# Layer 3 attention: sums of the folded exponentials and their reciprocals, two chunks per instruction

## The chip, the cores and the metric

One Trainium2 chip, 8 cores. Every core runs the same program on its own 2 of the 16 batch elements. The metric is the device time of the slowest core in microseconds (us), the median of several executions.

## What is computed

Four layers, each a cross attention over a context of 1500 keys and a feed-forward part, both gated into the tokens `x` (56 tokens of width 128 per batch element). The change touches only the attention of layer 3. It has 16 heads and attends to two sets of 1500 keys and values made from the same context; its softmax runs over the 56 queries, not over the keys:

```python
Q_ = _split_heads(Qp)
K_ = jnp.concatenate([_split_heads(K1p), _split_heads(K2p)], axis=1)
V_ = jnp.concatenate([_split_heads(V1p), _split_heads(V2p)], axis=1)
scores = jnp.einsum('bqd,bkd->bqk', Q_, K_) / np.sqrt(DIM).astype(np.float32)
A = jax.nn.softmax(scores, axis=1)
out = Q_ + jnp.einsum('bqk,bkd->bqd', A, V_)
```

So each key has, per head, a largest score, a sum of exponentials and a reciprocal of it, and the kernel multiplies the reciprocal into that key's row of values instead of into the probabilities.

## The kernel before

`layer3_attention` works on 48 chunks of 125 keys: 2 batch elements (24 chunks each) x 2 sets of keys x 12 chunks. A chunk's scores lie in PSUM as 125 keys (partitions) x 16 heads x 56 queries = 896 columns. Five engines each run a loop over steps m of their own instruction stream, bound to each other by counting semaphores; the lags (`TURN_LAG`, `FOLD_LAG` and so on) say how many steps behind the scores of chunk m a stage works. For one chunk:

- TensorE: `scores` (L2558, 8 products) into one of 3 PSUM slots; `turn` (L2582) transposes the negated largest scores; `subtract` (L2591) adds them to the scores; `weigh` (L2605, 8 records) multiplies the scaled values with the exponentials. Its order in a step is scores(m), keys and values of the next set where due, turn(m-1), weigh(m-8), subtract(m-1). scores(m) waits until the exponential of chunk m-3 has been taken.
- VectorE: `largest` (L2660, a maximum over 896 columns into 16), `high` and `low` (L2668, L2673: the negated maximum in two bf16 parts, `low` waits for `high`, `high` for `largest`), `total` (L2679, the sum over 448 folded columns) and `invert` (L2685, the reciprocal of 16 sums). In step m it issues largest(m), invert(m-5), high(m), low(m), total(m-4).
- ScalarE: `move_turned` (L2630) of chunk m-1, then `exp` (L2638) of chunk m-1, and the moves and roundings of the next set's keys (L2381, L2392).
- GpSimd: `fold` (L2723, adds the two halves of the queries, 896 to 448 columns) of chunk m-3, then `scale` (L2733, values times reciprocals) of chunk m-6, then the rests of the next set's keys (L2399).

The keys and values of the next set (12 chunks, in 3 pieces) are made between the steps, by the lists `KEYS_AT` and `VALUES_AT`. VectorE moves the values out of PSUM in `move_values` (L2417), at the start of its steps 6, 8, 10 (set 1), 18, 20, 22 (set 2) and 30, 32, 34 (set 3). The first piece of sets 2 and 3 overwrites values that `scale` still reads, so it waits for the last `scale` of the set before last:

```python
if piece == 0 and n >= SETS3:

    v.wait_ge(C.vs_ready, CHUNKS * (n - 1))
```

that is for scale(11) at step 18 and for scale(23) at step 30. After 24 chunks `extract` (L2690, L2693, L2695) takes the sums of a batch element out of PSUM: at VectorE's step 32 for the first, after the loop for the second. The buffers are rings: 9 chunks of exponentials, scaled values, sums and reciprocals (`RING`), 4 of folded exponentials (`FOLD_RING`); fold(m) waits for total(m-4).

## Time and profile before

| | us |
|---|---|
| median of 3 executions | 588.38 (586.61 to 589.93) |
| the profiled execution's own time | 579.48 |
| its span, slowest core (core 3) | 577.7 |
| spans of the 8 cores | 569.6 to 577.7 |
| VectorE busy in the span | 387.4 (67%) |
| TensorE busy in the span | 403.2 (70%) |
| chunks of layer 3: first L2660 to last L2660 | 432.8 to 546.0 |

The profile is one execution on the slowest core. Its time is 1.8 us above its span and 8.9 us under the median of the other executions. A row of the timeline gives the start of an instruction from the start of the span, its duration, the engine, the line, out<-in, the count, and in brackets how long the engine sat idle before it and what released it; a gap too small to be listed has no bracket. On VectorE the next instruction can start before the one ahead of it has ended, so the distance from start to start says what an instruction costs the engine, not its duration.

### The profile page before, as it was taken

Reading aid. Unit: us, or ns where it says so; the run is one execution under the profiler, and the core shown is the slowest. Engines: PE = TensorE matmul, PEld = TensorE weight load, DVE = VectorE, ACT = ScalarE, POOL = GpSimd, SP = SyncE. Lnnn points to the kernel's source line nnn. Section 1 sums busy time; section 2 is a strip of 40 time slices with the busy share of each in tenths; the row PEclk is TensorE's granted clock in tenths of the full one; section 3 lists DMA queues with packets and bytes.
Section 4 is the critical chain, followed back from the end, with each engine's and each line's share of the span. In section 5 each row is a group of like instructions: output and inputs, shape, how many; then the busy total and the mean of one; then the engine's idle time right before and its main releaser. Section 6 shows DMA issues by size and latency. Waiting matters only on the chain. (4 is left out here: it accounts for less than half of the span.)

```text
span 577.7 us, 10171 instructions; the slowest of 8 cores (569.6 to 577.7 us)
## 1 busy us (share of the span) xinstructions
PE 403.2 (70%) x3785; PEld 267.6 (46%) x3785; DVE 387.4 (67%) x961; ACT 280.0 (48%) x470; POOL 211.3 (37%) x211
## 2 busy tenths in 40 slices
PE   4796979985415887975826589973646768787733
PEld 1553665663213564754823367851443435353311
DVE  2722683675665897774569968646436879899955
ACT  1744442422422876863432459655335565655521
POOL 9020360720000421400009901006805879787820
PEclk9878695675555898895955789995669999999976
DMA  8600038084001053074972000004260716060000
GB/s 225 160 1 2 1 78 163 6 176 136 1 1 54 2 136 79 1 152 152 272 193 61 0 3 23 2 1 167 49 154 1 185 30 161 1 161 2 3 0 4
DMA packets 13500, 43.32 MB, mean 75 GB/s; under 512 B 1806, under 2 KB 2046, under 8 KB 13452
## 3 DMA queue, kind: packets, MB, share of 16 engines
q1 hardware_dynamic: 13452, 42.68, 28.9%
q8 instruction: 30, 0.49, 0.4%
q14 instruction: 18, 0.15, 0.1%
HBM read 23.61 MB, written 0.06 MB: 41 GB/s over the span
## 5 line engine op out<-in xcount | busy, mean ns | idle before, releaser
L2660 DVE TENSOR_REDUCE ps<-ps 125x16 f32<-125x896 f32 x48 | 52.5, 1093 | 14.0 <-PE ps L2558 13.8
L2638 ACT ACTIVATE probs<-ps 125x896 f32<-125x896 f32 x48 | 44.0, 917 | 30.9 <-PE ps L2591 30.9
L2723 POOL TENSOR_TENSOR folded<-probs 125x448 f32<-125x448 f32 x48 | 54.4, 1135 | 2.6 <-ACT probs L2638 1.6
L2591 PE MATMUL ps<-own_head,minus_top_T 128*128 128x448 bf16 x96 | 26.5, 358 | 17.4 <-ACT minus_top_T L2630 17.4
L773 POOL TENSOR_TENSOR scores<-scores,inverse 128x448 f32<-128x448 f32 x16 | 16.3, 1018 | 57.4 <-DVE inverse L729 57.3
L1652 ACT ACTIVATE parts_region<-parts_region,xn_T 112x1500 f32<-112x1500 f32 x16 | 24.8, 1548 | 20.2 <-DVE xn_T L1732 20.1
L1726 DVE CUSTOM_DVE_ANT_0 l1a_logits<-ps,l1a_mask 112x1000 f32<-112x1000 f32 (+1 forms) x32 | 28.7, 934 | 8.0 <-PE ps L1550 7.8
L1550 PE MATMUL ps<-k_rows,l2a_q_blocks 128*112 128x500 bf16 x48 | 22.2, 462 | 16.3 <-DVE xn_T L1726 13.7
L1286 POOL TENSOR_SCALAR tok_tmp<-scratch 128x500 f32<-128x500 f32 x6 | 3.6, 602 | 79.3 <-ACT scratch L1185 79.3
L1652 ACT ACTIVATE l1a_logits<-l1a_logits,xn_T 112x1500 f32<-112x1500 f32 x16 | 24.8, 1550 | 15.2 <-DVE xn_T L1732 15.1
L2679 DVE TENSOR_REDUCE sums<-folded 125x16 f32<-125x448 f32 x48 | 29.1, 605 | 0.3 <-POOL folded L2723 0.3
L383 ACT ACT_TABLE_LOAD x17 | 21.8, 1283 | 15.2 <-PEq L1519 10.9
L2558 PE MATMUL ps<-q_blocks,k_rows 128*128 128x112 bf16 x384 | 26.7, 213 | 3.4 <-PEq L2490 1.8
L528 PE MATMUL ps<-ctx,l0a_pack 128*32 128x320 f32 x256 | 22.3, 511 | 9.6 <-DMA ctx<-in_ctx 8.2
L2558 PEld LDWEIGHTS ps<-q_blocks,k_rows 128*128 128x128 bf16 x384 | 23.4, 98 | 12.2 <-DMA k_rows<-k_parts 2.0
L1726 DVE CUSTOM_DVE_ANT_0 parts_region<-ps,l2a_fside,l2a_row_floor 112x1000 f32<-112x1000 f32 x16 | 20.1, 1259 | 12.9 <-PE ps L1552 12.6
L1667 ACT ACTIVATE l1a_probs_T<-ps 125x448 f32<-125x448 f32 x48 | 22.9, 542 | 11.9 <-PE ps L1565 11.8
L2605 PE MATMUL ps<-probs,v_scaled 125*32 125x224 f32 x384 | 27.6, 361 | 1.3 <-POOL v_scaled L2733 1.3
L665 ACT ACTIVATE scores<-scores 128x448 f32<-128x448 f32 x16 | 9.2, 576 | 38.8 <-DVE scores L719 38.8
L370 PE MATMUL ps<-const_pack,scratch 112*128 112x112 f32 x22 | 6.2, 398 | 29.5 <-DVE scratch L338 26.9
L1667 ACT ACTIVATE l2a_probs_T<-ps 125x448 f32<-125x448 f32 x48 | 22.9, 543 | 7.9 <-PE ps L1565 7.9
L1565 PEld LDWEIGHTS ps<-const_pack,parts_region 112*125 112x125 f32 x192 | 25.2, 202 | 2.8 <-issue 1.3
(400 smaller groups left out, 1115.2 us busy)
## 6 DMA issues: line engine op xcount, KB each, us to landing
k_rows<-parts_region SPq DMA_DIRECT2D x24, 375.0 KB, 7.1
k_rows<-k_parts SPq DMA_DIRECT2D x24, 375.0 KB, 5.9
l2a_fside<-in_fside SPq DMA_DIRECT2D x8, 656.2 KB, 20.3
parts_region<-in_ctxT SPq DMA_DIRECT2D x4, 750.0 KB, 6.4
experts<-in_experts SPq DMA_DIRECT2D x6, 384.0 KB, 5.2
ctx<-in_ctxT SPq DMA_DIRECT2D x2, 750.0 KB, 7.6
l1a_mask<-in_mask SPq DMA_DIRECT2D x2, 656.2 KB, 15.6
l2a_mask<-in_mask SPq DMA_DIRECT2D x2, 656.2 KB, 7.0
```

The source lines that it names most:

```text
L528: ins = pe.matmul(ps[STRIP_ROWS * j:STRIP_ROWS * (j + 1), fill_banks(n) + c, 0:cols], wt[:, at:at + STRIP_ROWS], src[:, j * cols:(j + 1) * ...
L1565: ins = pe.transpose(ps[0:CH, T_BANK + g, j * TP:(j + 1) * TP], lg[:, t % 4, c * CH:(c + 1) * CH], k.ident[0:TP, 0:TP])
L1652: act.activation(lg[:, t % 4, :], lg[:, t % 4, :], ACT.Exp, bias=neg[:, u, t:t + 1], accum_out=sums[:, u, t:t + 1]).then_inc(p_ready, 1)
L1667: act.activation(pT[:, t // 2 % 2, g * GT:(g + n) * GT, t % 2 * TP:(t % 2 + 1) * TP].rearrange("p (g j) n -> p g j n", g=n), ps[0:CH, T_BA ...
L1726: v.tensor_tensor_reduce(by_bank(lg[:, t % 4, part_keys(i)], i), score_banks(i), by_bank(add[:, part_keys(i)], i), 1.0, low[:, u:u + 1] if ...
L2558: return pe.matmul(slot_banks(m)[:, t // (HT // 2), at * TP:(at + 1) * TP], C.kx[:, n % SETS3, t, c * CH:c * CH + 128], qx[:, b, t, :], st ...
L2591: ins = pe.matmul(heads(slot_banks(m)[:, a, :]), minus_T[:, m % SLOTS_S].rearrange("p a n -> p (a n)"), own_head[:, a * HEADS // 2:(a + 1) ...
L2605: ins = pe.matmul(ps[32 * g:32 * g + 32, O_BANK, 0:GQ], vs[:, m % RING, 32 * g:32 * g + 32], pr[:, m % RING, g * GQ:(g + 1) * GQ], start=( ...
L2638: act.activation(pr[:, m % RING, :].rearrange("p (a n) -> p a n", a=2), slot_banks(m)[0:CH], ACT.Exp).then_inc(exped, 1)
L2660: v.tensor_reduce(top(m).rearrange("p (a h) -> p a h", a=2), slot_banks(m)[0:CH].rearrange("p a (h q) -> p a h q", q=S), X, ALU.max).then_ ...
L2679: v.tensor_reduce(sums[:, m % RING, :], folded[:, m % FOLD_RING, :].rearrange("p (h q) -> p h q", h=HEADS), X, ALU.add).then_inc(sum_done, 1)
L2723: pool.tensor_tensor(folded[:, m % FOLD_RING, :].rearrange("p (h q) -> p h q", h=HEADS), z[:, :, 0:S // 2], z[:, :, S // 2:S], ALU.add).th ...
```

## The change

`total` takes two chunks in one instruction (2 x 448 columns into 2 x 16 sums) and `invert` two chunks (32 sums). Both are issued at the end of every second step, `invert` right behind the `total` whose result it waits for. They start at step 5 with chunks 0 and 1, so total(m-5, m-4) is issued in every odd step m, and an even step has neither. `INV_LAG` is gone; GpSimd's `scale` moves from chunk m-6 to chunk m-7 (`SCALE_LAG`), TensorE's `weigh` from chunk m-8 to m-9 (`PV_LAG`), `extract` of the first batch element from step 32 to 33. The rings grow from 9 to 10 chunks, since a pair must not straddle the end of one. `FOLD_RING` stays at 4, `move_values` stays at its steps and keeps its wait.

```diff
--- before.py
+++ after.py
@@ -2460,9 +2460,9 @@
     sem = lambda n: k.sem("l3a_" + n)
     HQ = HEADS * S
     PER, TOTAL = SETS3 * CHUNKS, B * SETS3 * CHUNKS
-    RING, FOLD_RING, SLOTS_S, SLOTS_P = 9, 4, 2, 3
-
-    TURN_LAG, SHIFT_LAG, FOLD_LAG, SUM_LAG, INV_LAG, SCALE_LAG, PV_LAG = 1, 1, 3, 4, 5, 6, 8
+    RING, FOLD_RING, SLOTS_S, SLOTS_P, SUM_RING = 10, 4, 2, 3, 10
+
+    TURN_LAG, SHIFT_LAG, FOLD_LAG, SUM_LAG, SCALE_LAG, PV_LAG = 1, 1, 3, 5, 7, 9
 
     S_BANK, O_BANK = 0, 7
     Q_BANK = 2
@@ -2475,7 +2475,7 @@
     pr = k.sb("probs3", [CH, RING, HQ], scope=scope)
     folded = k.sb("folded3", [CH, FOLD_RING, HQ // 2], scope=scope)
     vs = k.sb("v3_scaled", [CH, RING, D], scope=scope)
-    sums, rinv = (k.sb(n, [CH, RING, HEADS], scope=scope) for n in ("sums3", "rinv3"))
+    sums, rinv = (k.sb(n, [CH, SUM_RING, HEADS], scope=scope) for n in ("sums3", "rinv3"))
     minus = k.sb("minus_top3", [CH, FOLD_RING, 2 * HEADS], BF16, scope=scope)
     ext = k.sb("extract3", [128, 4, S], scope=scope)
     red = k.sb("extract3_sum", [128, S], scope=scope)
@@ -2675,14 +2675,16 @@
 
             def total(m):
 
-                v.wait_ge(fold_done, m + 1)
-                v.tensor_reduce(sums[:, m % RING, :], folded[:, m % FOLD_RING, :].rearrange("p (h q) -> p h q", h=HEADS),
-                                X, ALU.add).then_inc(sum_done, 1)
+                v.wait_ge(fold_done, m + 2)
+                v.tensor_reduce(sums[:, m % SUM_RING:m % SUM_RING + 2, :],
+                                folded[:, m % FOLD_RING:m % FOLD_RING + 2, :].rearrange("p z (h q) -> p z h q", h=HEADS),
+                                X, ALU.add).then_inc(sum_done, 2)
 
             def invert(m):
 
-                v.wait_ge(sum_done, m + 1)
-                v.reciprocal(rinv[:, m % RING, :], sums[:, m % RING, :]).then_inc(rinv_ready, 1)
+                v.wait_ge(sum_done, m + 2)
+                v.reciprocal(rinv[:, m % SUM_RING:m % SUM_RING + 2, :],
+                             sums[:, m % SUM_RING:m % SUM_RING + 2, :]).then_inc(rinv_ready, 2)
 
             def extract(b):
 
@@ -2694,7 +2696,7 @@
                 v.wait_ge(o_done, 2 * b + 2)
                 v.tensor_tensor(k.attT[:, b * S:(b + 1) * S], red[:], qT[:, b * S:(b + 1) * S], ALU.add).then_inc(att_moved, 1)
 
-            for m in range(TOTAL + INV_LAG):
+            for m in range(TOTAL + SUM_LAG):
                 if m % PER == PV_LAG and m > PER:
                     extract(m // PER - 1)
                 for n, piece in pieces_at(VALUES_AT, m, 1):
@@ -2703,13 +2705,12 @@
                     largest(m)
                 if m == 0:
                     C.move_values(v, 0, 2)
-                if m >= INV_LAG:
-                    invert(m - INV_LAG)
                 if m < TOTAL:
                     high(m)
                     low(m)
-                if SUM_LAG <= m < TOTAL + SUM_LAG:
+                if m >= SUM_LAG and (m - SUM_LAG) % 2 == 0:
                     total(m - SUM_LAG)
+                    invert(m - SUM_LAG)
             extract(B - 1)
 
         @block.gpsimd
@@ -2731,7 +2732,7 @@
                 pool.wait_ge(rinv_ready, m + 1)
                 by_head = lambda z: z.rearrange("p (h e) -> p h e", e=HD)
                 pool.tensor_tensor(by_head(vs[:, m % RING, :]), by_head(C.val[:, n % SETS3, c, :]),
-                                   rinv[:, m % RING, :].unsqueeze(2).to_broadcast([CH, HEADS, HD]),
+                                   rinv[:, m % SUM_RING, :].unsqueeze(2).to_broadcast([CH, HEADS, HD]),
                                    ALU.mult).then_inc(C.vs_ready, 1)
 
             for m in range(TOTAL + SCALE_LAG):
```

VectorE, the middle of the loop before, from one `low` to the `total` of the next step:

```order
L2673 SCALAR_TENSOR_TENSOR minus_top<-ps,minus_top 125x16
L2679 TENSOR_REDUCE sums<-folded 125x16
L2660 TENSOR_REDUCE ps<-ps 125x16
L2685 RECIPROCAL rinv<-sums 125x16
L2668 TENSOR_SCALAR minus_top<-ps 125x16
L2673 SCALAR_TENSOR_TENSOR minus_top<-ps,minus_top 125x16
L2679 TENSOR_REDUCE sums<-folded 125x16
```

The same place in the changed kernel, around a move of values:

```order
L2679 TENSOR_REDUCE sums<-folded 125x32
L2686 RECIPROCAL rinv<-sums 125x32
L2417 TENSOR_TENSOR v<-ps,l3a_pack 125x512
L2660 TENSOR_REDUCE ps<-ps 125x16
L2668 TENSOR_SCALAR minus_top<-ps 125x16
L2673 SCALAR_TENSOR_TENSOR minus_top<-ps,minus_top 125x16
L2660 TENSOR_REDUCE ps<-ps 125x16
L2668 TENSOR_SCALAR minus_top<-ps 125x16
L2673 SCALAR_TENSOR_TENSOR minus_top<-ps,minus_top 125x16
L2679 TENSOR_REDUCE sums<-folded 125x32
L2686 RECIPROCAL rinv<-sums 125x32
```

The reciprocal has left the place between the maximum and `high` and stands behind the sum it needs; a move of values stands in a step without a sum.

GpSimd at the start of the loop, before (`k_rest`, `k_parts`: the rests of the next set's keys):

```order
L2399 TENSOR_TENSOR k_rest<-k_T,k_parts 128x500
L2723 TENSOR_TENSOR folded<-probs 125x448 x2
L2399 TENSOR_TENSOR k_rest<-k_T,k_parts 128x500
L2399 TENSOR_TENSOR k_parts<-k_rest,k_parts 128x500
L2723 TENSOR_TENSOR folded<-probs 125x448 x2
L2733 TENSOR_TENSOR v_scaled<-v,rinv 125x128
```

And now:

```order
L2399 TENSOR_TENSOR k_parts<-k_rest,k_parts 128x500
L2724 TENSOR_TENSOR folded<-probs 125x448 x2
L2399 TENSOR_TENSOR k_rest<-k_T,k_parts 128x500
L2399 TENSOR_TENSOR k_parts<-k_rest,k_parts 128x500
L2724 TENSOR_TENSOR folded<-probs 125x448
L2734 TENSOR_TENSOR v_scaled<-v,rinv 125x128
```

The first `scale` stood behind the 4th fold and stands behind the 5th, and so with every later one: scale(11) stood behind fold(14) and now stands behind fold(15).

## Rows read from the trace of the kernel before

**Rows 1.** The page of the profile: its first line.

```profile
span 577.7 us, 10171 instructions; the slowest of 8 cores (569.6 to 577.7 us)
```

**Rows 2.** Groups of instructions, 432 to 556 us: count, busy, mean ns, idle before.

```profile
L2660 DVE TENSOR_REDUCE ps<-ps 125x16 f32<-125x896 f32 x48 | 52.5, 1093 | 14.0 <-PE ps L2558 13.8
...
L2679 DVE TENSOR_REDUCE sums<-folded 125x16 f32<-125x448 f32 x48 | 29.1, 605 | 0.3 <-POOL folded L2723 0.3
...
L2685 DVE RECIPROCAL rinv<-sums 125x16 f32<-125x16 f32 x48 | 11.7, 244 | 0.2
```

**Rows 3.** Timeline of VectorE (DVE), one step of the late chunks.

```profile
530.45 1.09 DVE L2660 TENSOR_REDUCE ps<-ps 125x16 f32<-125x896 f32 x1
531.44 0.24 DVE L2685 RECIPROCAL rinv<-sums 125x16 f32<-125x16 f32 x1
531.60 0.14 DVE L2668 TENSOR_SCALAR minus_top<-ps 125x16 bf16<-125x16 f32 x1
531.78 0.17 DVE L2673 SCALAR_TENSOR_TENSOR minus_top<-ps,minus_top 125x16 bf16<-125x16 f32 x1
531.87 0.61 DVE L2679 TENSOR_REDUCE sums<-folded 125x16 f32<-125x448 f32 x1
532.40 1.09 DVE L2660 TENSOR_REDUCE ps<-ps 125x16 f32<-125x896 f32 x1
```

**Rows 4.** Timeline of VectorE, step 4, which has no reciprocal yet.

```profile
442.61 1.10 DVE L2660 TENSOR_REDUCE ps<-ps 125x16 f32<-125x896 f32 x1 [1.25 <-PE ps L2558]
443.75 0.17 DVE L2668 TENSOR_SCALAR minus_top<-ps 125x16 bf16<-125x16 f32 x1
443.95 0.17 DVE L2673 SCALAR_TENSOR_TENSOR minus_top<-ps,minus_top 125x16 bf16<-125x16 f32 x1
444.05 0.61 DVE L2679 TENSOR_REDUCE sums<-folded 125x16 f32<-125x448 f32 x1
```

**Rows 5.** Timeline of VectorE after the last maximum, the reciprocal behind its sum.

```profile
547.47 0.61 DVE L2679 TENSOR_REDUCE sums<-folded 125x16 f32<-125x448 f32 x1
548.12 0.25 DVE L2685 RECIPROCAL rinv<-sums 125x16 f32<-125x16 f32 x1
548.28 0.56 DVE L2679 TENSOR_REDUCE sums<-folded 125x16 f32<-125x448 f32 x1
```

**Rows 6.** Groups of instructions of the whole span, other lines of VectorE.

```profile
L952 DVE TENSOR_REDUCE hidden_max<-hidden 88x1 f32<-88x896 f32 x4 | 4.2, 1072 | 0.0
...
L2177 DVE RECIPROCAL slot_wsum<-slot_wsum 128x128 f32<-128x128 f32 x1 | 1.0, 953 | 0.0
```

**Rows 7.** Timeline of VectorE, chunks 12 and 17, two value moves, a low.

```profile
465.61 1.10 DVE L2660 TENSOR_REDUCE ps<-ps 125x16 f32<-125x896 f32 x1 [2.12 <-PE ps L2558]
...
478.06 1.10 DVE L2660 TENSOR_REDUCE ps<-ps 125x16 f32<-125x896 f32 x1 [0.68 <-PE ps L2558]
...
480.23 0.69 DVE L2417 TENSOR_TENSOR v<-ps,l3a_pack 125x512 f32<-125x512 f32 x1
...
491.17 0.17 DVE L2673 SCALAR_TENSOR_TENSOR minus_top<-ps,minus_top 125x16 bf16<-125x16 f32 x1
...
509.02 0.69 DVE L2417 TENSOR_TENSOR v<-ps,l3a_pack 125x512 f32<-125x512 f32 x1
```

**Rows 8.** Timeline of GpSimd (POOL): scale(11), scale(12), scale(24), the last four.

```profile
479.72 0.41 POOL L2733 TENSOR_TENSOR v_scaled<-v,rinv 125x128 f32<-125x128 f32 x1
...
481.18 0.41 POOL L2733 TENSOR_TENSOR v_scaled<-v,rinv 125x128 f32<-125x128 f32 x1
...
509.98 0.41 POOL L2733 TENSOR_TENSOR v_scaled<-v,rinv 125x128 f32<-125x128 f32 x1
...
550.87 1.50 POOL L2733 TENSOR_TENSOR v_scaled<-v,rinv 125x128 f32<-125x128 f32 x4
```

**Rows 9.** Timeline of ScalarE (ACT): the copy of turned maxima of two chunks.

```profile
492.37 0.25 ACT L2630 ACTIVATE minus_top_T<-ps 32x128 bf16<-32x128 f32 x1
...
532.28 0.27 ACT L2630 ACTIVATE minus_top_T<-ps 32x128 bf16<-32x128 f32 x1
```

## The prediction

> **What bounds the kernel now.** I read the page for the scale [rows 1], then the groups of instructions of the stage. VectorE's maximum (L2660) runs 48 times and has 14.0 us of idle time before it, nearly all spent waiting for TensorE's scores [rows 2]; the list of waits puts that on 16 of the 48 steps. In the rest VectorE waits for nobody. The timeline shows such a step [rows 3]: from maximum to maximum 532.40 - 530.45 = 1.95 us, without a gap, and from chunk 30 to 47 VectorE has no gap either. So the stage has two kinds of stretch: steps paced by VectorE (1.95 us) and steps paced by the chain ScalarE, TensorE, scores (about 2.7 us: the 1.95 and an idle of 0.68, as ahead of maximum 17 [rows 7]), while the next set of keys is made. Only in the first kind does VectorE's own work count.
>
> **The VectorE work of a pair of chunks.** What counts is the distance from start to start. Before, [rows 3]: maximum to reciprocal 0.99, reciprocal to `high` 0.16, `high` to `low` 0.18, `low` to sum 0.09, sum to next maximum 0.53; 1.95 per chunk, 3.90 per pair.
>
> The reciprocal is almost free there. The maximum ends at 531.54, the reciprocal had started at 531.44, and `high`, which needs the maximum, starts at 531.60, 0.06 after its end. In a step without reciprocal [rows 4] `high` starts 0.04 after the end (442.61 + 1.10 = 443.71, 443.75): 1.14 from start to start where it was 1.15. `high` to `low` is then 0.20, `low` to what follows 0.09 to 0.10.
>
> - Step without sum (even): 1.14 + 0.20 + 0.09 = 1.43.
> - Step with sum (odd): 1.14 + 0.20 + 0.10 to the sum. A reciprocal that waits for its sum starts 0.65 after the sum's start for 448 columns (547.47 to 548.12) [rows 5]. Another 448 columns add 0.47: a reduction of 896 columns out of SBUF takes 1.072 [rows 6], against 0.605 for 448 [rows 2]. So 1.12. The reciprocal lets the next instruction go after 0.16 when it has 16 columns (548.12 to 548.28) [rows 5]. Its time goes with the columns: 953 ns for 128 [rows 6], 244 for 16 [rows 2], 6.3 ns a column, so 16 more cost 0.10, and the distance is 0.26. Together 2.82.
>
> The pair takes 4.25 instead of 3.90, **0.35 more**, though busy time falls: two sums and two reciprocals were 1.70 busy, the new ones 1.07 + 0.345 = 1.42. The reciprocal loses its cover (+0.26), its wait for the sum exposes the sum's end (+0.06), and small changes make the rest. Bounds for the sum's and reciprocal's distances: at best 1.00 and 0.16 (second half streamed, wait hidden, 32 columns like 16), a pair of 4.03, +0.13; at worst twice a single sum to its reciprocal, 1.30 and 0.32, +0.59. I take the middle, since each part has a row of its own.
>
> **The waits that move.** At step 18 the move of values waits for scale(11), which ends at 479.72 + 0.41 = 480.13 [rows 8]; the move starts 0.10 later, at 480.23 [rows 7]. The last `scale` of the set already ends this wait today. Now one more fold stands ahead of scale(11), so it takes the place of scale(12), 481.18 [rows 8], and the move starts 1.46 later. GpSimd cannot run ahead there: its rests of keys are released by ScalarE's roundings, which the change does not touch. VectorE itself would be there at 478.06 + 2.82 = 480.88, and the wait ends at 481.69: 0.8 us idle. Queued behind it on VectorE are the move and maximum 18, and TensorE's next piece of values waits for the move. The second place, step 30, is the same: scale(23) ended 0.1 ahead of the move at 509.02 [rows 7], and its new place is that of scale(24), 509.98 [rows 8], less 0.41 and one fold; again +1.46 against the pace of ScalarE and GpSimd.
>
> **The sum.**
>
> - Chunks 0 to 17: 0. The excess of 0.35 per pair falls between chunks 7 and 12 and is covered by VectorE's wait of 2.12 before maximum 12, where new key rows come in [rows 7]; in chunks 13 to 17 the pair has 5.4 us of time for 4.25 of work. With that cover gone the excess would be about 1.
> - Step 18: +1.46. Chunks 18 to 22, two pairs: +0.70, so chunk 22 is late by 2.16.
> - Here ScalarE's chain takes over. Its copy of chunk 22 starts at 492.37 [rows 9], 1.20 after `low` starts (491.17) [rows 7]; where nothing else is in the way it is 0.50 (531.78 to 532.28) [rows 3, 9]. So 0.70 of slack goes, and 1.46 passes on to chunks 23 to 29, which go at ScalarE's pace.
> - Step 30: +1.46, now 2.92.
> - Chunks 30 to 47, all VectorE's: 9 steps of 1.43 and 8 of 2.82 are 35.4, where 17 x 1.95 are 33.2: +2.3 (the moves and `extract` are in both). Now 5.2.
> - End: nothing runs beside it. The last sum is longer by 0.47 and the last reciprocal by 0.10 behind the last fold, and `scale` of chunk 46 now waits as well as that of 47; one costs (1.50 - 0.41) / 3 = 0.36 [rows 8]. That is 0.93, of which TensorE's last products had some slack; between 0.4 and 0.9, I take 0.65.
>
> Together **+5.9 us**. On the profiled execution's own 579.48 that is 585.4; it lies 8.9 under the median of the runs shown, 588.38, and the difference is carried over to the median: **594.3**. The DMAs, TensorE's and ScalarE's work and the number of columns are unchanged: nothing. The larger rings cost no time. `weigh` one step later costs nothing in the loop, since it waits for `scale` only and its result is read once per 24 chunks. `extract` at step 33 blocks VectorE as it did at 32: nothing either way.
>
> **Rivals.** A difference under 0.5% (2.9 us) can't be told from none in this kernel.
>
> 1. *Busy time is what counts*: faster. The pair sheds 1.70 - 1.42 = 0.28 us, or 0.38 if 32 columns cost a reciprocal no more than 16, in the 11 or so pairs that VectorE paces: -3.1 to -4.2 us, 584 to 585, if GpSimd also has scale(11) and scale(23) ready in time. For it: VectorE is the pacing engine and 48 instructions go. Against it: the reciprocal starts before the maximum ends [rows 3], so its duration is not on the path today. It decides once a waiting reciprocal starts less than 1.0 after a two-chunk sum. 8%.
> 2. *An instruction costs its start distance and its wait nothing*: `high` 1.00 behind the maximum, then 0.18 and 0.09; with the sum another 1.00 and 0.26; a pair of 3.80, -0.10 each, -1.1 in all. With 0.65 at the end and no longer wait at the moves: 588, no difference. Against it: the 0.65 to the waiting reciprocal [rows 5] beside the 0.53 to an unrelated maximum [rows 3]. 7%. The Trainium skill has this rule: "VectorE: DVE Perf Modes", section "Rules for kernel authors", says to minimize the count of operations and not of semaphores, since the flush between two operations comes anyway. By that rule the time is the 588 of this rival; the rows of this case disagree by 0.12 us per wait.
> 3. *Part of it is hidden*: GpSimd gets scale(11) and scale(23) done when VectorE arrives (-1.6 in all), and the distances are near their lower end (+0.13 a pair, -2): +2 to +3 us, 590.5 to 591.5. For it: both moves fall short by only 0.1 today, and a shift in GpSimd's pace could win that back. 17%.
> 4. *More than this*: the alternation of 1.43 and 2.82 starves TensorE or ScalarE in their turn, since the PSUM slots are only three. Each of the 9 late pairs then loses another 0.3: +8.5, 597. Against it: the pair gives TensorE and ScalarE 4.25 for what they do today in 3.90 with no gap on VectorE [rows 3]. 6%.
>
> **The numbers.** The forecast has 62%, and its own range from the two bounds (10.5 paced pairs, -0.22 or +0.24 each) is 592 to 596.8. To leave out no more than 2 in 10 the range takes in most of rival 3 and part of 4: 589.8 to 597. Faster by over 0.5%: 8%, rival 1. Within: rival 2, half of rival 3, and the lowest edge of the forecast with the spread of the medians, 19%. Slower: 73%.
>
> **What would show it.** In the profile after: L2679 at about 1.07 us and L2686 at about 0.345, 24 of each; the reciprocal 1.1 behind its sum; maxima alternating by 1.43 and 2.82 from chunk 34 on; a gap of about 0.8 before the moves of steps 18 and 30, released by GpSimd's L2734; the last maximum about 5.2 later from the first than before. I am wrong if the two distances add up to 3.9 or less, if those gaps are missing, or if VectorE's idle time shows that scores come late in the late chunks.

## The result and the profile after

The changed kernel takes 591.81 us (median of 20 runs, 585.75 to 595.45); the kernel before 585.71 (20 runs, the three shown before the change among them). The medians differ by 6.1 us. The ratio, here and below, leaves out executions in which one half of the chip ran slowed at a lower clock or which took over 1.5% more than the kernel's fastest, so it can differ from that of the medians: it is 1.0133, 95% interval 1.0102 to 1.0163, slower by 7.8 us, between 6.0 and 9.5. The forecast was slower by 5.9 us, 1.0%, and 594.3 us in all; the kernel before came out 2.7 us under the 588.38 on which that total stood. The profiled execution's own time is 591.79, its span 590.0 on core 1.

The page after: its first line, and the groups of the two lines that wait more or less than before (columns as in rows 2).

```profile
span 590.0 us, 10170 instructions; the slowest of 8 cores (583.7 to 590.0 us)
...
L2660 DVE TENSOR_REDUCE ps<-ps 125x16 f32<-125x896 f32 x48 | 51.8, 1078 | 14.6 <-PE ps L2558 14.6
L2724 POOL TENSOR_TENSOR folded<-probs 125x448 f32<-125x448 f32 x48 | 54.4, 1136 | 16.7 <-DVE sums L2679 13.5
```

The maximum is nearly as in [rows 2]. New is 13.5 us in which GpSimd's fold waits for VectorE's sums. I had no term for it.

Core 1 is not the core to compare: TensorE ran at its lower level there for part of chunks 3 to 7, as it does on some cores in the kernel before (experiment 1). Core 2 was at full clock in this stage until after chunk 34. The two new groups there:

```profile
L2679 DVE TENSOR_REDUCE sums<-folded 125x32 f32<-125x896 f32 x24 | 25.8, 1073 | 1.0 <-POOL folded L2724 1.0
...
L2686 DVE RECIPROCAL rinv<-sums 125x32 f32<-125x32 f32 x24 | 8.5, 353 | 2.5
```

And the timeline of VectorE in late chunks, where [rows 3] stood before:

```profile
538.33 1.09 DVE L2660 TENSOR_REDUCE ps<-ps 125x16 f32<-125x896 f32 x1
...
539.75 1.07 DVE L2679 TENSOR_REDUCE sums<-folded 125x32 f32<-125x896 f32 x1
540.93 0.35 DVE L2686 RECIPROCAL rinv<-sums 125x32 f32<-125x32 f32 x1
541.20 1.03 DVE L2660 TENSOR_REDUCE ps<-ps 125x16 f32<-125x896 f32 x1
542.27 0.17 DVE L2668 TENSOR_SCALAR minus_top<-ps 125x16 bf16<-125x16 f32 x1
...
542.57 1.09 DVE L2660 TENSOR_REDUCE ps<-ps 125x16 f32<-125x896 f32 x1
```

From 538.33 to 541.20 is the odd step, 2.87; from there to 542.57 the even one, 1.37; together 4.24 to 4.25. No idle time is noted in these rows, yet the pair is longer than the 3.90 of before although less of it is busy; only the group of the reciprocals has idle time ahead of it, 2.5 us or 0.10 each: the reciprocal starts 0.11 after its sum has ended. The reciprocal starts 1.18 behind its sum, and the next maximum 0.27 behind the reciprocal.

The moves of values at steps 18 and 30, same core, with the reciprocal ahead of the first:

```profile
481.03 0.35 DVE L2686 RECIPROCAL rinv<-sums 125x32 f32<-125x32 f32 x1
482.05 0.69 DVE L2417 TENSOR_TENSOR v<-ps,l3a_pack 125x512 f32<-125x512 f32 x1 [0.67 <-POOL v_scaled L2734]
...
512.39 0.69 DVE L2417 TENSOR_TENSOR v<-ps,l3a_pack 125x512 f32<-125x512 f32 x1 [0.68 <-POOL v_scaled L2734]
```

Both wait 0.67 or 0.68 for GpSimd's `scale`; those of before [rows 7] started at once.

The start of a maximum, counted from maximum 0, in the kernel before (core 6) and in the change (core 2), shows where the time goes. The last line is from the last maximum to the span's end.

| chunk | before | after | difference so far | forecast |
|---|---|---|---|---|
| 17 | 45.46 | 45.44 | 0.0 | 0 |
| 18 | 48.24 | 49.68 | +1.4 | +1.46 |
| 22 | 57.23 | 59.36 | +2.1 | +2.16 |
| 29 | 74.26 | 75.77 | +1.5 | +1.46 |
| 30 | 77.04 | 80.02 | +3.0 | +2.92 |
| 34 | 88.09 | 90.83 | +2.7 | +3.6 |
| 47 | 113.44 | 118.07 | +4.6 | +5.2 |
| to the end | 31.70 | 33.05 | +1.35 more | +0.65 more |

The sum is +6.0 where I had +5.9. Three of its parts were not what I had written: from 30 to 34 the change is faster than forecast, from 34 on it is slower (27.24 against 25.35, +1.89, for a forecast of +1.6), and the end grows by twice what I had put down.

**The end.** VectorE after the last maximum, core 2:

```profile
551.05 1.09 DVE L2660 TENSOR_REDUCE ps<-ps 125x16 f32<-125x896 f32 x1
...
556.40 1.09 DVE L2679 TENSOR_REDUCE sums<-folded 125x32 f32<-125x896 f32 x1 [0.99 <-POOL folded L2724]
557.59 0.35 DVE L2686 RECIPROCAL rinv<-sums 125x32 f32<-125x32 f32 x1
559.51 0.39 DVE L2692 TENSOR_TENSOR extract<-ps,const_pack 128x224 f32<-128x224 f32 x1 [1.57 <-PE ps L2605]
```

and GpSimd in the same stretch:

```profile
553.70 1.15 POOL L2724 TENSOR_TENSOR folded<-probs 125x448 f32<-125x448 f32 x1 [1.28 <-DVE sums L2679]
...
555.16 1.13 POOL L2724 TENSOR_TENSOR folded<-probs 125x448 f32<-125x448 f32 x1
556.25 1.14 POOL L2734 TENSOR_TENSOR v_scaled<-v,rinv 125x128 f32<-125x128 f32 x3
558.02 0.77 POOL L2734 TENSOR_TENSOR v_scaled<-v,rinv 125x128 f32<-125x128 f32 x2 [0.63 <-DVE rinv L2686]
```

The last sum starts 5.35 after the last maximum, its reciprocal 1.19 later, `extract` 1.92 after that: 8.46. The kernel before, on its core 3:

```profile
546.05 1.09 DVE L2660 TENSOR_REDUCE ps<-ps 125x16 f32<-125x896 f32 x1
...
550.95 0.62 DVE L2679 TENSOR_REDUCE sums<-folded 125x16 f32<-125x448 f32 x1 [0.28 <-POOL folded L2723]
551.60 0.25 DVE L2685 RECIPROCAL rinv<-sums 125x16 f32<-125x16 f32 x1
553.12 0.39 DVE L2690 TENSOR_TENSOR extract<-ps,const_pack 128x224 f32<-128x224 f32 x1 [1.26 <-PE ps L2605]
```

There it is 4.90, 0.65 and 1.52: 7.07. So +0.45 ahead of the last sum, +0.54 for the sum, +0.40 for the two scales.

**The clock.** Stretches of 6 us on core 2 of the change (busy time of the engines with counts, then TensorE's granted clock, DMA share, GB/s):

```profile
515.00:521.00 6.00, 5.26 (x62) 3.21 (x58) 5.69 (x13) 2.54 (x6) 4.27 (x6) 1.00 0.64 135
521.00:527.00 6.00, 3.33 (x38) 1.40 (x35) 5.69 (x13) 2.18 (x4) 2.96 (x4) 0.89 0.00 0
527.00:533.00 6.00, 5.56 (x68) 2.97 (x66) 5.38 (x11) 3.46 (x7) 3.51 (x5) 0.83 0.01 3
```

The granted clock is 0.89 and 0.83 in two stretches and 1.00 around them, a mixture of the full 2.4 GHz and the half, 1.2. TensorE's timeline in it:

```profile
522.55 0.55 PE L2591 MATMUL ps<-own_head,minus_top_T 128*128 128x448 bf16 x2
525.37 0.20 PE L2582 MATMUL ps<-ident,minus_top 125*32 125x64 bf16 x1 [1.88 <-DVE minus_top L2673]
...
526.13 0.93 PE L2591 MATMUL ps<-own_head,minus_top_T 128*128 128x448 bf16 x2
```

After 1.88 us without work the same two products take 0.93 instead of 0.55. From chunk 36 to 40 it is 8.85 us on this core where two pairs at 4.25 are 8.5: the spell costs 0.36 there, which is what the stretch from 34 on has too much. All eight cores of this profile have it, those of the kernel before none; from chunk 34 to 47 they take 27.0 to 28.0 us, where a core of the same kernel without the spell (experiment 8) takes 26.9, so it costs them 0.1 to 1.2.

### The profile page after: what moved, and what is told of

Read it like the earlier page. It is cut to its first block and busy times, and to the rows that moved or that the text cites. A ratio compares the mean times of both kernels' runs of the same rounds, so it can differ in the third digit from the quotient of the medians.

```text
span 590.0 us, 10170 instructions; the slowest of 8 cores (583.7 to 590.0 us)
## 1 busy us (share of the span) xinstructions
PE 410.6 (70%) x3785; PEld 272.6 (46%) x3785; DVE 389.8 (66%) x913; ACT 279.5 (47%) x470; POOL 210.9 (36%) x211
## 5 line engine op out<-in xcount | busy, mean ns | idle before, releaser
L2724 POOL TENSOR_TENSOR folded<-probs 125x448 f32<-125x448 f32 x48 | 54.4, 1136 | 16.7 <-DVE sums L2679 13.5
L2591 PE MATMUL ps<-own_head,minus_top_T 128*128 128x448 bf16 x96 | 28.4, 380 | 19.1 <-ACT minus_top_T L2630 19.0
L2558 PEld LDWEIGHTS ps<-q_blocks,k_rows 128*128 128x128 bf16 x384 | 25.0, 103 | 12.1 <-issue 4.1
L2558 PE MATMUL ps<-q_blocks,k_rows 128*128 128x112 bf16 x384 | 28.4, 220 | 1.9 <-PEq L2490 1.8
L1565 PEld LDWEIGHTS ps<-const_pack,parts_region 112*125 112x125 f32 x192 | 27.3, 216 | 2.9 <-issue 1.5
L370 PE MATMUL ps<-const_pack,scratch 112*128 112x112 f32 x22 | 6.7, 431 | 29.5 <-DVE scratch L338 26.9
L1565 PE MATMUL ps<-const_pack,parts_region 112*125 112x112 f32 x192 | 27.2, 299 | 0.0
```

Source lines behind the costliest of these rows:

```text
L1565: ins = pe.transpose(ps[0:CH, T_BANK + g, j * TP:(j + 1) * TP], lg[:, t % 4, c * CH:(c + 1) * CH], k.ident[0:TP, 0:TP])
L2558: return pe.matmul(slot_banks(m)[:, t // (HT // 2), at * TP:(at + 1) * TP], C.kx[:, n % SETS3, t, c * CH:c * CH + 128], qx[:, b, t, :], st ...
L2591: ins = pe.matmul(heads(slot_banks(m)[:, a, :]), minus_T[:, m % SLOTS_S].rearrange("p a n -> p (a n)"), own_head[:, a * HEADS // 2:(a + 1) ...
L2724: pool.tensor_tensor(folded[:, m % FOLD_RING, :].rearrange("p (h q) -> p h q", h=HEADS), z[:, :, 0:S // 2], z[:, :, S // 2:S], ALU.add).th ...
```

## The experiments

Each ratio is to the kernel before, executed beside the experiment.

**1. The kernel before once more.** Nothing edited.

> The kernel before, once more, for its trace alone. Theory 1 (VectorE's start distances and the two moved waits make the difference): from the first to the last L2660 113.2 to 113.6 us on every core whose granted clock stays at 1.00. Theory 2 (a good part of the difference is TensorE's granted clock falling to the lower level inside the stage, which the changed kernel provokes): in the kernel before at most 1 or 2 of 8 cores show such a spell, none of them near chunk 34, where the changed kernel has one on all 8 cores. If 4 or more cores show spells here too, the early spells are chance and not the change.

Measured: 582.3 us. Cores 0, 3 and 4 have a half-level spell at chunks 3 to 7 and their last maximum at 116.6, 117.9 and 116.6; the other five have it at 113.2 to 114.0, the end everywhere at 31.3 to 31.8. So early spells come without the change: 3 cores here, 1 in the first profile of the kernel before (at chunk 11), 5 in the change's.

**2. The reciprocal behind its sum, chunk by chunk** (kernel before):

```diff
-                if m >= INV_LAG:
-                    invert(m - INV_LAG)
...
                     total(m - SUM_LAG)
+                    invert(m - SUM_LAG)
```

> One chunk per instruction as before, only the reciprocal of the chunk moved right behind the sum it waits for. Theory 1 (start distances count, the reciprocal was covered by the end of the maximum): a step paced by VectorE goes from 1.95 to 1.14 + 0.20 + 0.10 + 0.65 + 0.16 = 2.25 us; from chunk 30 to 47 +5.1, from the first to the last L2660 113.4 -> about 119.3, the kernel +6 us (+1.0%), though no instruction was added or lengthened. Rival (busy time counts): 0. Rival (an issue distance counts, a wait costs nothing): 0.

Measured: 590.02 us against 585.88, ratio 1.0029 (0.9982 to 1.0076): the interval leaves out the 1.0% that I expected, and holds both no difference and what the trace shows. The step is 2.18 on VectorE instead of 1.95 (I had 2.25): the sum lets its reciprocal start after 0.64, this the next maximum after 0.17, and `high` then starts 1.07 after that. From chunk 30 to 47 it took 39.95 where it had been 36.42, and the last maximum came 3.9 later, not 5.9, since the chunks that ScalarE paces took the excess back. The place of the reciprocal alone costs 0.23 a chunk, 0.46 a pair; pairing takes only 0.11 of that back (4.36 against 4.25).

**3. The lags alone** (kernel before, scale 7 and weigh 9 behind, ring of ten):

```diff
-    RING, FOLD_RING, SLOTS_S, SLOTS_P = 9, 4, 2, 3
+    RING, FOLD_RING, SLOTS_S, SLOTS_P = 10, 4, 2, 3
...
-    TURN_LAG, SHIFT_LAG, FOLD_LAG, SUM_LAG, INV_LAG, SCALE_LAG, PV_LAG = 1, 1, 3, 4, 5, 6, 8
+    TURN_LAG, SHIFT_LAG, FOLD_LAG, SUM_LAG, INV_LAG, SCALE_LAG, PV_LAG = 1, 1, 3, 4, 5, 7, 9
```

> The kernel before with only the lags of scale and weigh one step longer (7 and 9, rings of 10); sums and reciprocals stay single. Theory 1: the moves of values at steps 18 and 30 start 1.4 to 1.5 us later against the pace of ScalarE, 0.7 of the first is absorbed before chunk 26; chunk 18 +1.46, chunk 29 +0.8, chunk 30 and 47 +2.2, and 0.2 to 0.4 at the end: +2.5 us in all. Rival (GpSimd runs ahead and has scale(11) and scale(23) done): 0 at chunks 18 and 30, 0.3 at the end.

Measured: 587.54 us, ratio 1.0006 (0.996 to 1.0052), too wide to show the 2.5 us that I expected or to rule them out. Chunk 18 stands at 49.4, late by the forecast 1.46 with no pair in the kernel; chunk 30 is 2.4 late; but by chunk 34 only 1.45 of that is left, and as much at the last maximum. That was the first sign that `extract`, one step later, got shorter. The end is up to 0.6 longer.

**4. The reciprocal for two chunks under the next maximum** (the change; `invert` one step later, between `largest` and `high`):

```diff
...
+                if m > SUM_LAG and (m - SUM_LAG) % 2 == 1:
+                    invert(m - SUM_LAG - 1)
                 if m < TOTAL:
...
-                    invert(m - SUM_LAG)
```

> The changed kernel with the two-chunk reciprocal put between the next step's maximum and its high, so that it has its cover again. Theory 1: even step 0.99 + 0.26 + 0.18 + 0.09 = 1.52, odd step 1.14 + 0.20 + 0.10 + 1.00 = 2.44, a pair of 3.96 instead of 4.25; chunks 30 to 47 about 2.5 shorter, first to last L2660 118.1 -> 115.2 on an undisturbed core, the kernel about 3 us faster than the changed one and 4 to 5 slower than before (the moved waits and the end stay). Rival (the sum's own end is the larger part of the excess): a pair of 4.15 or more.

VectorE's timeline in it, core 3, a pair from 527.01 to 530.92:

```profile
527.01 1.09 DVE L2660 TENSOR_REDUCE ps<-ps 125x16 f32<-125x896 f32 x1
...
530.42 0.34 DVE L2686 RECIPROCAL rinv<-sums 125x32 f32<-125x32 f32 x1
530.68 0.11 DVE L2668 TENSOR_SCALAR minus_top<-ps 125x16 bf16<-125x16 f32 x1
...
530.92 1.09 DVE L2660 TENSOR_REDUCE ps<-ps 125x16 f32<-125x896 f32 x1
```

Measured: 589.72 us, ratio 1.005 (1.0005 to 1.0094). A pair takes 3.91 and the last maximum stands at 114.6 to 115.4 on seven cores, both close to what I expected (3.96 and 115.2). The cover of the maximum is worth 0.34 a pair.

**5. Sum for two, reciprocal for one and covered:**

```diff
...
-                v.wait_ge(sum_done, m + 2)
-                v.reciprocal(rinv[:, m % SUM_RING:m % SUM_RING + 2, :],
-                             sums[:, m % SUM_RING:m % SUM_RING + 2, :]).then_inc(rinv_ready, 2)
+                v.wait_ge(sum_done, m + 1)
+                v.reciprocal(rinv[:, m % SUM_RING, :], sums[:, m % SUM_RING, :]).then_inc(rinv_ready, 1)
...
+                if m > SUM_LAG:
+                    invert(m - SUM_LAG - 1)
```

> Sum for two chunks as in the change, but a reciprocal for each chunk alone, made each step between the next maximum and high, as before. Theory (a reciprocal is free under a maximum and costs its distance elsewhere, so what the change loses is the cover, while the two-chunk sum by itself saves a little): the pair takes 3.85 to 3.92 (3.91 with the two-chunk reciprocal in that place, 4.25 in the change), the last maximum is 114.5 to 115.2 from the first, the time 588.5 to 589.5. Rival (the number of instructions counts, so two reciprocals cost more than one wherever they stand): a pair of 4.05 or more and a last maximum at 116 or later.

VectorE's timeline in it, core 2, a pair from 529.91 to 533.75:

```profile
529.91 1.09 DVE L2660 TENSOR_REDUCE ps<-ps 125x16 f32<-125x896 f32 x1
530.91 0.24 DVE L2686 RECIPROCAL rinv<-sums 125x16 f32<-125x16 f32 x1
...
531.33 1.08 DVE L2679 TENSOR_REDUCE sums<-folded 125x32 f32<-125x896 f32 x1
532.33 1.09 DVE L2660 TENSOR_REDUCE ps<-ps 125x16 f32<-125x896 f32 x1
...
533.75 1.09 DVE L2660 TENSOR_REDUCE ps<-ps 125x16 f32<-125x896 f32 x1
```

Measured: 586.88 us, ratio 1.0065 (0.9986 to 1.0143), which settles nothing by itself; the trace does. The pair takes 3.84 and the last maximum is at 113.7 to 114.3 on six cores, both a little under the ranges that I gave. The rival falls: one instruction more, and the pair is shorter than with the reciprocal for two (3.91), since `high` waits 0.16 behind a reciprocal of 16 columns and 0.26 behind one of 32. Behind the sum for two an unrelated maximum starts after 1.00, the dependent reciprocal of the change after 1.18.

| sums | reciprocals | a pair, us |
|---|---|---|
| for one | for one, covered (before) | 3.90 |
| for one | for one, behind the sum (2) | 4.36 |
| for two | for two, behind the sum (the change) | 4.25 |
| for two | for two, covered (4) | 3.91 |
| for two | for one, covered (5) | 3.84 |

**6. The change with the old lags**, 6 and 8:

```diff
-    TURN_LAG, SHIFT_LAG, FOLD_LAG, SUM_LAG, SCALE_LAG, PV_LAG = 1, 1, 3, 5, 7, 9
+    TURN_LAG, SHIFT_LAG, FOLD_LAG, SUM_LAG, SCALE_LAG, PV_LAG = 1, 1, 3, 5, 6, 8
```

> The changed kernel with the two lags back (scale 6 chunks behind, values times probabilities 8), sums and reciprocals still in pairs. Theory (the longer lags put scale(11) and scale(23) behind one more fold and so delay both moves of values; the pair of 4.25 does the rest): no idle time of VectorE ahead of the two moves, chunk 18 within 0.4 of where it is in the kernel before (45.4 + about 2.9 from the first maximum, 1.4 earlier than in the change), chunk 30 about 2.4 earlier than in the change, the last maximum 115.5 to 116.5 from the first on undisturbed cores (118.1 in the change, 113.3 before); time about 588.5. Rival (the pair itself makes the moves late, because scale(11) and scale(23) now wait for a sum made for two): chunk 18 stays 1.4 late and chunk 30 2.9 late, last maximum at 118 or more. On the clock: if the half-level spell near chunk 34 follows the gap of the move and extract coming together with an odd step, it should be gone on most cores here.

Measured: 590.69 us, ratio 1.0106 (1.0062 to 1.0149). The moves wait for nobody, as the theory has it, but less is won than I had counted: on the five cores without an early spell chunk 18 is at 48.7 to 48.9 (0.8 earlier than in the change, not 1.4), chunk 30 at 78.2 to 78.4 (1.7 earlier, not 2.4), the last maximum at 116.4 to 116.7. The rest is VectorE's own odd step, the 0.65 (480.88 less 480.23) of the prediction. The late spell is on two cores instead of eight. The total hardly moves, because the end is 34.2 to 34.6 on these cores instead of 33.1. GpSimd's timeline, core 2:

```profile
544.20 0.41 POOL L2734 TENSOR_TENSOR v_scaled<-v,rinv 125x128 f32<-125x128 f32 x1 [1.29 <-DVE rinv L2686]
544.56 1.13 POOL L2724 TENSOR_TENSOR folded<-probs 125x448 f32<-125x448 f32 x1
545.65 0.41 POOL L2734 TENSOR_TENSOR v_scaled<-v,rinv 125x128 f32<-125x128 f32 x1
546.02 1.13 POOL L2724 TENSOR_TENSOR folded<-probs 125x448 f32<-125x448 f32 x1
```

The `scale` of an even chunk now comes one step after its sum and waits 1.29 for the reciprocal made for two; the folds queue behind it, the last one starts 4.86 after the last maximum (4.11 in the change), and `extract` 9.96 (8.46). What the lags give back in the loop they take at the end. Once reciprocals come in pairs, the longer lag is needed; its price is the late moves.

**7. Six buffers for the folds** (the change):

```diff
-    RING, FOLD_RING, SLOTS_S, SLOTS_P, SUM_RING = 10, 4, 2, 3, 10
+    RING, FOLD_RING, SLOTS_S, SLOTS_P, SUM_RING = 10, 6, 2, 3, 10
```

> The changed kernel with six buffers for the folded exponentials instead of four. Theory (at the end GpSimd's fold of the last chunks waits for the two-chunk sum to free a buffer, and that is the part of the end that I did not predict): the idle time ahead of L2724 that DVE's sums release goes from 13.5 us to near nothing, the maxima stand where they stand in the change (last 118.0 from the first on undisturbed cores), and the stretch from the last maximum to the end falls from 33.1 to 32.3 or 32.5. Rival (that wait hides behind GpSimd's other work, and the end is longer only by the instructions themselves): the stretch stays at 33.0 to 33.2. Either way the time is within 1 us of the change's.

Measured: 592.42 us, ratio 1.0089 (1.0037 to 1.014). GpSimd's fold no longer waits for a sum, only for ScalarE; the last maximum is at 118.0, and the end 32.9 to 33.0 on the cores without an early spell: 0.1 shorter, not 0.6 to 0.8. My theory of the longer end fell, and the 13.5 us of the fold's wait cost nothing. What held the fold with six buffers is ScalarE: the last exponentials come in short succession after an even step of 1.37, the last one 3.03 after the last maximum (in the kernel before 2.74).

**8. The change once more.** Nothing edited.

> The changed kernel again, nothing edited. If the half-level spell of TensorE's clock near chunk 34 belongs to the change, it is there again on at least six of the eight cores, and the last maximum of undisturbed cores is at 118.0 to 118.2; if it was chance, it is on three or fewer. The early spells (chunks 3 to 7) were on 5 of 8 cores of the change's first profile, and on 1 and 3 of 8 in two profiles of the kernel before: as chance they may be on any number, and the slowest core will be one that has one.

Measured: 591.74 us. The spell near chunk 34 is there on seven of eight cores; the eighth had one at chunks 12 to 17 instead. The last maximum is at 117.9 to 118.1 on six cores, the end 33.0 to 33.1. No core has a spell at chunks 3 to 7. So the late spell belongs to the change, and the early ones do not.

**9. weigh and extract one step later, nothing else** (kernel before):

```diff
-    RING, FOLD_RING, SLOTS_S, SLOTS_P = 9, 4, 2, 3
+    RING, FOLD_RING, SLOTS_S, SLOTS_P = 10, 4, 2, 3
...
-    TURN_LAG, SHIFT_LAG, FOLD_LAG, SUM_LAG, INV_LAG, SCALE_LAG, PV_LAG = 1, 1, 3, 4, 5, 6, 8
+    TURN_LAG, SHIFT_LAG, FOLD_LAG, SUM_LAG, INV_LAG, SCALE_LAG, PV_LAG = 1, 1, 3, 4, 5, 6, 9
```

> The kernel before with the values-times-probabilities step 9 chunks behind instead of 8, and extract with it (ring of ten, scale still 6 behind). Theory (the first extract waits for nobody when it comes one step later, and that saved 0.9 us in the change; the late moves came from the scale lag alone): chunk 18 and chunk 30 stand where they stand in the kernel before (48.0 to 48.4 and 76.8 to 77.1 on undisturbed cores), from chunk 30 to 34 it takes 10.1 instead of 11.1, the last maximum is 112.2 to 112.6 from the first (113.2 to 113.6 before), the end stays at 31.7, time about 0.9 below the kernel before, which the ratio cannot show. Rival (the 0.9 belongs to the step being longer in the change anyway): 30 to 34 stays at 11.0.

Measured: 589.48 us against 589.23 (6 and 17 runs, 581.87 to 606.03), which gives no ratio. In the trace chunk 18 is at 48.0 to 48.4 and chunk 30 at 76.8 to 77.2 on the four cores without an early spell: the weigh lag moves neither. From 30 to 34 it takes 10.22 instead of 11.06, and the last maximum is at 112.4 on two of the four and at 113.0 and 113.1 on the two with a late spell; the end is 31.7. Here is why, first in the kernel before, VectorE's last part of `extract`:

```profile
514.56 1.13 DVE L2695 TENSOR_TENSOR att_T<-extract_sum,q_T 128x56 f32<-128x56 f32 x1
```

GpSimd at that time:

```profile
514.48 1.13 POOL L2723 TENSOR_TENSOR folded<-probs 125x448 f32<-125x448 f32 x1
```

The same two lines in this experiment, core 1:

```profile
513.46 0.29 DVE L2695 TENSOR_TENSOR att_T<-extract_sum,q_T 128x56 f32<-128x56 f32 x1
```

```profile
512.54 1.14 POOL L2723 TENSOR_TENSOR folded<-probs 125x448 f32<-125x448 f32 x1 [0.21 <-ACT probs L2638]
```

An addition of 56 columns, both of whose inputs lie in SBUF, ends 0.07 or 0.08 after GpSimd's fold ends (515.69 and 515.61; 513.75 and 513.68), however long that leaves it; beside no fold, as in the change, it takes 0.22. With the old lags in the change (6) it took 0.78, and again ended 0.07 behind a fold. The Trainium skill states this as a rule ("SBUF — State Buffer", section "Who interferes with whom"): a VectorE instruction with two SBUF inputs and a GpSimd instruction that reads SBUF exclude each other, and the later one waits until the earlier has finished. These rows agree.

**10. GpSimd's scale ahead of its fold** (the change):

```diff
-                if FOLD_LAG <= m < TOTAL + FOLD_LAG:
-                    fold(m - FOLD_LAG)
                 if m >= SCALE_LAG:
                     scale(m - SCALE_LAG)
+                if FOLD_LAG <= m < TOTAL + FOLD_LAG:
+                    fold(m - FOLD_LAG)
```

> The changed kernel with GpSimd's order turned round within a step: scale of chunk m-7 ahead of the fold of chunk m-3. Theory (the moves of values are late only because one more fold stands ahead of scale(11) and scale(23); with scale first they have the place they had before): no idle time ahead of the two moves, chunk 18 about 1.4 earlier than in the change (48.2 to 48.6 from the first maximum), chunk 30 about 2.8 earlier (77.2 to 77.6), the last maximum 114.8 to 115.5, no half-level spell of the clock near chunk 34, since that followed the late move; the end 33.1 to 33.5. Time about 589. Rival (GpSimd is behind by its own load and not by this order, or folds that come later hold up the sums): chunk 30 later than 78.5, or the end above 34.

Measured: 593.1 us (4 runs), ratio 1.0122 (1.0021 to 1.0222). The moves are on time again: no idle time ahead of them, chunk 18 at 48.9 to 49.3, about 0.8 earlier than in the change, chunk 30 at 78.4 to 78.8, the last maximum at 116.1 to 116.8 on six cores. I had counted the whole 1.46 as gain, but VectorE's own odd step keeps 0.65 of it, as in experiment 6. The rival holds for the end: 34.2 to 34.4 on these cores. Again it is a fold queued behind a `scale` that waits 1.29:

```profile
547.59 0.41 POOL L2734 TENSOR_TENSOR v_scaled<-v,rinv 125x128 f32<-125x128 f32 x1 [1.29 <-DVE rinv L2686]
547.96 1.14 POOL L2724 TENSOR_TENSOR folded<-probs 125x448 f32<-125x448 f32 x1
```

The spell near chunk 34 is still there on six cores, so it does not come from the late move.

**11. The last two chunks one by one** (the change; the loop's pairs end at chunk 45, then sum and reciprocal of 46 and of 47 alone):

```diff
...
+            one(TOTAL - 2)
+            one(TOTAL - 1)
```

> The changed kernel, only the last two chunks summed and inverted one by one. Theory (of the 1.4 that the end grew, 0.94 come from the last sum, reciprocal and scale being made for two, all on the path, and 0.45 from the last exponentials and folds coming later): the loop as in the change, extract of the second batch starts 7.5 after the last maximum (8.46 in the change, 7.07 before), the stretch from the last maximum to the end 32.1 (33.05 and 31.7). Rival (the last fold alone sets the end): it stays above 32.7.

VectorE at the end, core 7 (last maximum at 545.35):

```profile
550.63 0.62 DVE L2686 TENSOR_REDUCE sums<-folded 125x16 f32<-125x448 f32 x1 [0.16 <-POOL folded L2734]
551.28 0.25 DVE L2689 RECIPROCAL rinv<-sums 125x16 f32<-125x16 f32 x1
553.18 0.39 DVE L2700 TENSOR_TENSOR extract<-ps,const_pack 128x224 f32<-128x224 f32 x1 [1.64 <-PE ps L2605]
```

and GpSimd:

```profile
549.45 1.14 POOL L2734 TENSOR_TENSOR folded<-probs 125x448 f32<-125x448 f32 x1
550.55 1.87 POOL L2744 TENSOR_TENSOR v_scaled<-v,rinv 125x128 f32<-125x128 f32 x5
```

Measured: 591.73 us (2 runs). `extract` starts 7.83 after the last maximum, not 7.5, and the end is 32.4 to 32.9, between theory and rival. The pair at the end costs 0.63 of the 1.39 (8.46 less 7.83). The other 0.76 are nearly all the last fold's end, 0.38 later (5.24 after the last maximum instead of 4.86), and a fifth `scale` behind it, where the kernel before had four [rows 8], 0.37: with a scale lag of 7 one more is left over behind the last fold.

**12. What was left standing, in one kernel:** sums for two, reciprocals for one and covered (5), scale ahead of fold (10), lags 7 and 9, the last two chunks apart (11):

```diff
...
+            for m in range(TOTAL - 4, TOTAL):
+                if m >= TOTAL - 2:
+                    total_one(m)
+                invert(m)
```

> What the experiments left standing, in one kernel: sums for two chunks, reciprocals for each chunk under the next maximum, scale ahead of fold on GpSimd, lags 7 and 9, and the last two chunks summed one by one. Expected from the parts: pairs of 3.84 (3.90 before), moves on time, extract shorter by 0.9, so the last maximum 111.8 to 112.8 from the first on undisturbed cores, against 113.2 to 113.6 in the kernel before; the end 31.7 to 32.3; together 0.5 to 1.5 us below the kernel before, at the edge of what the ratio can show (0.9975 to 1.0). Rival (the order on GpSimd costs as much as the moves gave): last maximum above 114 or the end above 33, no faster than before.

VectorE at its end, core 3:

```profile
545.58 1.09 DVE L2660 TENSOR_REDUCE ps<-ps 125x16 f32<-125x896 f32 x1
...
553.62 0.39 DVE L2697 TENSOR_TENSOR extract<-ps,const_pack 128x224 f32<-128x224 f32 x1 [1.26 <-PE ps L2605]
```

and GpSimd's:

```profile
549.91 0.41 POOL L2744 TENSOR_TENSOR v_scaled<-v,rinv 125x128 f32<-125x128 f32 x1
550.27 1.14 POOL L2734 TENSOR_TENSOR folded<-probs 125x448 f32<-125x448 f32 x1
```

Measured: 585.13 us (12 runs) against 589.23 (17), ratio 0.9994 (0.9942 to 1.0046): no difference from the kernel before is shown. The last maximum is at 112.7 to 112.9 on seven cores, 0.6 better than before and at the upper edge of what I had expected; the end, 32.6 to 32.7 on most, is 0.95 worse and outside it. `extract` starts 8.04 after the last maximum, because the folds stand behind the scales: the last fold starts 4.69 after it, where the kernel before has 3.73. It costs about what the loop gave. All eight cores have the late spell, though the pairs are as short as in experiment 5, which had it on one.

## Why the forecast held, point by point

- **The pair of 4.25** is the measured one. The parts were off by little and in both directions: 1.18 instead of 1.12 from the sum to its reciprocal, 0.27 instead of 0.26 behind it, and the next maximum, fresh behind a reciprocal, lets `high` start after 1.07 instead of 1.14. The even step is 1.37 and not 1.43, the odd one 2.87 and not 2.82. The reason, that the reciprocal loses its cover, is shown by experiments 4 and 5 beside 2.
- **The waits that move.** The first stands at 0.67 for a forecast of 0.8, and the delay at 1.44 to 1.47 for 1.46, at both places. Experiment 3 has the delay without pairs and 9 has it gone with the scale lag back at 6, so it is the scale lag and nothing else.
- **Chunks 0 to 17: 0, and 0.70 of slack in ScalarE's stretch.** Measured 0.0 and 0.62.
- **"`extract` at step 33 blocks VectorE as it did at 32: nothing either way"** failed. It was worth -0.94 (from 30 to 34, +2.7 less +3.0 is -0.24, where two pairs add 0.70). I had read the 1.13 of its last instruction as its own time; it was a wait for GpSimd. Experiment 9 shows it alone, -0.83.
- **Chunks 34 to 47.** Six pairs and one even step add 1.5 of the 1.89; the other 0.36 is TensorE's clock, for which I had no term. The kernel before had none of it, but rival 4's question, whether the alternation starves TensorE, was the place to ask. As a rival it failed: scores are not late in the late chunks beyond that spell.
- **The end** was mis-sized: 0.65 taken, 1.35 measured. The three parts that I listed came to 0.93 and were paid in full (0.54 and 0.40), without the slack that I took off. Missing was the 0.45 ahead of them, the last exponential and fold being late. Experiment 11 adds that taking the pair away at the end would not have won the rest back, since a fifth `scale`, left over by the longer lag, then stands in its place.
- **Rival 1**, busy time, had 0.28 us less busy per pair, and the pair grew by 0.35. **Rival 2**: the wait costs 0.18 behind a sum of 896 columns (1.18 against 1.00, experiment 5) and 0.12 behind 448. The rule that I cited from the Trainium skill ("VectorE: DVE Perf Modes", section "Rules for kernel authors") is to save instructions and not semaphores. By it this wait would be 0, and these rows disagree. **Rival 3** did not come about: GpSimd won nothing back.

That the total of one core came to +6.0 owes something to chance: -0.94 and the two excesses of 0.36 and 0.70 nearly cancel. What stays open is the distance from 6.0 to the 7.8 of the runs. The medians of all runs differ by 6.1 and the interval begins at 6.0, so it need not be anything. Early spells can make it: on core 1 the granted clock was 0.75, 0.50 and 0.61 in the three stretches from 443 to 461 us, chunk 12 stood at 36.26 instead of 33.0, and this core was the slowest. Such spells come and go with the execution: experiment 1 has them on three cores of the kernel before, experiment 8 at chunks 3 to 7 on none of the change.

Open as well is what brings on the late spell. Counting cores with a granted clock under 0.97 in a stretch between 509 and 539 us: 8, 7, 6, 8, 6 and 8 in the change and in experiments 8, 7, 11, 10 and 12; 4, 3, 2, 2 and 1 in 2, 4, 6, 9 and 5; none in 3 and in two profiles of the kernel before. The old lags make it rare, the late moves do not explain it (10), long odd steps do not either (12). Nor does TensorE's rest ahead of the products of chunk 34 by itself. It is 1.88 us in the change and in 7, 8, 10 and 11, with the spell on 35 of 40 cores, and 1.01 in the kernel before and in 3, with none on 24; but it is 1.01 in 9 too, with two, and 1.48 both in 5, with one, and in 12, with all eight. No run here separates what does.

## What to carry to other kernels

An instruction that starts beside the tail of a longer, independent one costs only its start distance; before merging two such instructions, ask whether the merged one still has that place, since the place was worth 0.34 us a pair here and the merging of the sums 0.06, while merging the covered reciprocals lost 0.07. A chunk of lag added for one engine's sake moves that engine's results past other work in every queue, and leaves one more of them behind the last step: look up who waits there, at the seams between sets and at the end. And a short instruction with a long time in a timeline is a wait until shown otherwise: see what the neighbour engine ends at that moment.

## What the hardware did that I had not expected

- VectorE's addition of two SBUF inputs, 56 columns, took 0.22 us alone and, by the kernel, 0.29 to 1.14 us beside a GpSimd fold; where it is shown or named above it ended 0.07 to 0.08 us behind it.
- A reciprocal of 32 columns lets the next instruction start 0.10 later than one of 16 even where it runs beside the end of a maximum (0.26 and 0.16); a maximum that starts behind a reciprocal is 1.03 long instead of 1.09.
- TensorE's granted clock fell to its lower level near step 34 in 15 of 16 cores of the change and in none of 16 of the kernel before, around a rest of 1.88 us (1.01 in the kernel before), and the pair of products then took 0.93 us instead of 0.55.
- Spells at chunks 3 to 7 hit none to five of eight cores of one and the same kernel and cost such a core up to 4.2 us in the change's profile (core 4, chunk 12 at 37.23 instead of 33.0), most of what the change itself costs.
